# A graph layer with a mixer and routed experts: the front part in two-tile steps, degrees from the edge runs, layer one's node products beside the mixer's output

**Trace summary.** How to read it: one execution, slowest core, us unless ns; L and a number is a source line. 1 busy time by engine, 2 the same in 40 slices (tenths; PEclk the granted TensorE clock), 3 DMA queues, 4 the chain that set the end, 5 groups by cost and what they waited for, 6 DMA issues and landing times. The chain is left out here.

```text
span 1023.4 us, 19733 instructions
## 1 busy us (share of the span) xinstructions
PE 836.2 (82%) x6563; PEld 549.6 (54%) x6564; DVE 587.8 (57%) x1082; ACT 354.1 (35%) x798; POOL 207.5 (20%) x205
## 2 busy tenths in 40 slices
PE   0357667698899999999999999582599999999920
PEld 0234445354344444444444445481599999999920
DVE  7977986555474224222151235878467777777706
ACT  0434644723120112101021123290255656555510
POOL 6104333000000010001000111100244444444310
PEclk9977776999899999999999999855699999999965
DMA  9000000000000000000000332741111111111108
GB/s 290 12 1 1 1 1 1 1 1 2 1 1 0 0 1 1 1 0 0 1 0 2 119 126 83 264 167 42 27 47 46 46 46 51 41 51 43 39 25 293
DMA packets 35194, 47.90 MB, mean 47 GB/s; under 512 B 5690, under 2 KB 29748, under 8 KB 35028
## 3 DMA queue, kind: packets, MB, share of 16 engines
q1 hardware_dynamic: 27776, 34.82, 10.1%
q0 software_dynamic: 4544, 12.20, 3.8%
q10 hardware_dynamic: 2836, 0.38, 0.3%
HBM read 36.44 MB, written 10.95 MB: 46 GB/s over the span
## 5 line engine op out<-in xcount | busy, mean ns | idle before, releaser
L1137 PE MATMUL ps<-mem 128*128 128x128 f16 (+3 forms) x1376 | 332.2, 267 | 13.0 <-DVE mem L914 4.4
L1138 PE MATMUL ps<-mem 128*128 128x128 f16 (+3 forms) x1376 | 333.9, 267 | 0.0
L1139 PE MATMUL ps<-mem 128*128 128x128 f16 (+3 forms) x1376 | 333.1, 266 | 0.0
L1329 PE MATMUL ps<-mem 128*128 (+1 forms) x1200 | 255.4, 374 | 0.0
L1329 PEld LDWEIGHTS ps<-mem 128*128 128x128 f16 x1200 | 117.4, 98 | 135.6
L1137 PEld LDWEIGHTS ps<-mem 128*128 128x128 f16 (+1 forms) x1376 | 135.9, 99 | 56.6 <-issue 13.5
L1138 PEld LDWEIGHTS ps<-mem 128*128 128x128 f16 (+1 forms) x1376 | 135.9, 99 | 34.9 <-issue 1.6
L1139 PEld LDWEIGHTS ps<-mem 128*128 128x128 f16 (+1 forms) x1376 | 136.2, 99 | 33.7 <-issue 2.2
L753 DVE TENSOR_TENSOR mem<-ps,mem 128x512 f32 (+2 forms) x30 | 19.0, 674 | 205.5 <-PE ps L1329 205.5
L1117 ACT ACTIVATE mem<-ps,mem 128x128 f32<-128x128 f32 x352 | 95.5, 383 | 110.2 <-PE ps L1139 110.2
L459 POOL TENSOR_TENSOR mem<-mem 128x512 f32<-128x512 f32 (+1 forms) x30 | 38.0, 1284 | 334.0 <-ACT mem L1068 334.0
(11 more groups left out here) (244 smaller groups left out, 841.5 us busy)
## 6 DMA issues: line engine op xcount, KB each, us to landing
mem<-L_ffn_W SPq DMA_DIRECT2D x16, 1024.0 KB, 7.6
mem<-yrows SPq DMA_DIRECT2D x8, 512.0 KB, 7.3
xrows<-mem SPq DMA_DIRECT2D x5, 512.0 KB, 9.0
out<-mem SPq DMA_DIRECT2D x4, 512.0 KB
mem<-x SPq DMA_DIRECT2D x2, 768.0 KB, 5.5
mem<-L_gnn_W SPq DMA_DIRECT2D x3, 512.0 KB, 9.6
mem<-L_gnn_Wf SPq DMA_DIRECT2D x4, 256.0 KB, 10.1
mem<-L_ffn_b SPq DMA_DIRECT2D x1, 1024.0 KB, 4.7
```

The source lines that it names most:

```text
L1137: pe.matmul(out_, w_hi, x_hi, start=first, stop=False)
L1138: pe.matmul(out_, w_hi, x_lo, start=False, stop=False)
L1139: return pe.matmul(out_, w_lo, x_hi, start=False, stop=last)
L1329: ins = pe.matmul(ps[:, bass.ds(2 * (c % 2) + f, 1), 0:n], g_[:, s_, f * P:(f + 1) * P], at[:, bass.ds(c * NT + s_, 1), 0:n], start=s_ == ...
```

**Starting point.**

| | before |
|---|---|
| median of 3 runs | 1024.41 us |
| profiled execution, its own time | 1025.2 us |
| its span in the trace | 1023.4 us |
| TensorE busy | 836.2 us (82%) |
| VectorE busy | 587.8 us (57%) |
| ScalarE busy | 354.1 us (35%) |
| GpSimd busy | 207.5 us (20%) |
| mean granted TensorE clock | 0.903 |

**Task.**

```
xn = layernorm(x)                                # x: 2500 nodes x 256
# three edge convolutions over 42500 sorted edges
h = xn; xs = [xn]
for W, b in layers:                              # m = [h_dst, h_src - h_dst] @ W + b
    s = segment_sum(m, dst); cnt = segment_sum(ones, dst)
    h = relu(s / max(cnt, 1)); xs.append(h)
gnn = concat(xs) @ Wf + bf
# mixer: 8 heads of 32
q, k, v = split(xn @ w_qkv + b_qkv)
k = ln(k) * kln_g + kln_b;  v = ln(v) * vln_g + vln_b
out = q @ (k.T @ v / 2500)                       # per head
mix = gelu((out + xn) @ w1 + b1) @ w2 + b2 + xn
x = x + gnn + mix
x = x + experts(layernorm(x))                    # 8 experts, the best 2 for each node
```

**Modification.** Setup: the weights of keys and values are centred and split first, ScalarE normalises half of the tiles, and the other weights' splits move into the loop over keys and values. Keys and values take ten steps of two tiles instead of five of four; their bias comes in as a product (`sel` with `brow`), their squares and their normalised values are read from PSUM, and K's scale and shift are applied to the finished head matrices, for which a product of ones with V is added. The degrees come from the relative targets of the runs (`rel_t`, `deg_hot`), five products. The second matrix of the mixer and layer one's node products share a tile of PSUM per step; two barriers are met only if the edges are unsorted, and layer one sums the first chunk's neighbours ahead of the degrees.

```diff
 # VectorE, keys and values
-            for b in range(NT // 4):
-                g0 = sum(G_BATCH) * b
-                v.wait_ge(S("kv"), b + 1)
...
-                for t in range(4):
-                    ins = v.scalar_tensor_tensor(kv_z[:, t], ps[:, t, :], 1.0 / WS, bias_kv, ALU.mult, ALU.add)
-                ins.then_inc(S("kv_z"), 1)
...
+            variances(0)
+            hot(0)
+            for j in range(NKV):
+                normalise(j)
+                hot(2 * j + 1)
+                if j + 1 < NKV:
+                    variances(j + 1)
+                weight_low(j)
+                if j + 1 < NKV:
+                    hot(2 * j + 2)
+            weight_low(NKV)
 # TensorE, keys and values
+            def keys_values(j):
+                if j >= 2:
+                    pe.wait_ge(S("kn"), j - 1)
+                for t in range(2):
+                    o, bank = (2 * j + t) * P, 2 * (j % 2) + t
+                    for k in range(KD):
+                        three(ps[:, bank, :], ht_hi[:, k, o:o + P], ht_lo[:, k, o:o + P], wkv_hi[:, k], wkv_lo[:, k], k == 0, False)
+                    ins = pe.matmul(ps[:, bank, :], sel[0:33, :], brow[0:33, :], start=False, stop=True)
+                ins.then_inc(S("kv"), 1)
+            def moments(j):
+                pe.wait_ge(S("kn"), j + 1)
+                for t in range(2):
...
+                    for G in range(KD):
+                        pe.matmul(ps[:, 4 + G, 0:P + 1], row[:, G * P:(G + 1) * P], row[:, D + G * (P + 1):D + (G + 1) * (P + 1)], start=first, stop=last and G == 1)
+                    ins = pe.matmul(ps[:, 4, P + 1:3 * (P + 1)], ones[0:n, :], row[:, D:D + 2 * (P + 1)], start=False, stop=last)
+                ins.then_inc(S("kv_used"), 1)
...
+            for j in range(NKV):
+                sums(2 * j)
+                moments(j)
+                sums(2 * j + 1)
+                if j + 2 < NKV:
+                    keys_values(j + 2)
 # GpSimd
-            for b in range(NT // 4):
-                pool.wait_ge(S("kn"), b + 1)
...
-                    ins = pool.tensor_tensor(k3, k3, gbkv[:, 0:1, :].to_broadcast([P, HEADS, HC]), ALU.mult)
...
-                    ins = pool.tensor_tensor(k3, k3, gbkv[:, 1:2, :].to_broadcast([P, HEADS, HC]), ALU.add)
-                ins.then_inc(S("k_ready"), 1)
-            barrier(pool)
 # VectorE, head matrices
+            v.tensor_scalar(kvt, kvt, cols[:, 106:107], None, ALU.mult)
+            step(v.tensor_scalar(row_b, row_b, cols[:, 107:108], None, ALU.mult))
+            step(v.tensor_tensor(kvt, kvt, row_b, ALU.add))
 # TensorE, the mixer's output and layer one's node products
             for t in range(NT):
-                if t >= 3:
-                    pe.wait_ge(S("mix_acc"), t - 2)
...
+                bank, n = ps[:, BANK[t % 4]], slice(t * P, (t + 1) * P)
+                pe.wait_ge(S("h1_lo"), 2 * (t // 4) + 2)
+                pe.wait_ge(S("g_lo"), t + 1)
                 for k in range(KD):
+                    wbh, wbl = (w[:, 0, k].rearrange("p w d -> p (w d)") for w in (wbf_hi, wbf_lo))
+                    three(bank, ht_hi[:, k, n], ht_lo[:, k, n], wbh, wbl, k == 0, False)
+                for k in range(KD):
+                    three(bank[:, D:2 * D], h1_hi[:, t, k], h1_lo[:, t, k], w2_hi[:, k], w2_lo[:, k], False, False)
+                pe.matmul(bank[:, D:2 * D], sel[0:34, :], bout16[0:34, :], start=False, stop=True).then_inc(S("g"), 1)
                 if t % 2:
-                    sums(OUT0 + G_OUT * (t // 2), G_OUT)
-                if t in (5, 9, 13):
-                    degrees((t - 5) // 4)
...
+                    sums(HOT_G + t // 2)
...
-            degrees(3)
-            degrees(4)
-            barrier(pe)
 # TensorE, layer one
+                if l == 0:
+                    pe.wait_ge(S("grp_free"), NU)
+                    neighbours(0, 512)
+                    pe.wait_ge(S("deg_hot"), 1)
+                    for c in range(NC):
+                        pe.matmul(ps[:, DEG_BANK[c], :].rearrange("p (k j d) -> p k j d", j=2, d=GW), onesq,
+                                  deg_hot[:, 64 * c:64 * (c + 1)].rearrange("p k d j -> p k j d"), start=True, stop=True).then_inc(S("deg"), 1)
+                    pe.wait_ge(S("rcnt"), 1)
+                    own(0, 512)
+                    pe.wait_ge(S("rcnt"), NC)
+                with pe.Fori(1 if l == 0 else 0, NC - 1) as c:
+                    own(c, 512)
+                    neighbours(c, 512)
```

More of the change, by code:

```diff
@@ L127, in build @@
         C_B = RC_B + 15360
-        key_t, lo_t = (view(C_B + 2720 + 768 + 2 * NG * i, [NG], F16) for i in range(2))
+        key_t, lo_t, rel_t = (view(C_B + 2720 + 768 + 2 * NG * i, [NG], F16) for i in range(3))
+        sel = view(C_B + 2720 + 768 + 6 * NG, [P], F16)
+        deg_hot = view(RC_B, [NG // 2, GW, 2], F16)
+        deg_tmp = view(RC_B + 10240, [512], F16)
         R_B0 = C_B + 2720
@@ L288, in build @@
         X_PARTS = ((0, 6), (6, 13), (13, NT - 1))
[L289 to L298, removed]
+        DEG_BANK = (4, 2, 3, 6, 7)
+        X_BANK = (2, 3, 0, 1)
+        NKV = NT // 2
+        HOT_FOLD = 2 * NKV
+        HOT_H1 = HOT_FOLD + 3
+        HOT_G = HOT_H1 + NC
+        HOT_LAST = HOT_G + NT // 2
+        NHOT = NG // BG
+        assert HOT_LAST <= NHOT
+        assert SETS * HOT_H1 < 3 * UC and SETS * HOT_G <= 4 * UC
         BANK = (2, 3, 0, 1)
@@ L564, in _ @@
[L564 to L574, removed]
+            v.tensor_scalar(msum, msum, 1.0 / HC, None, ALU.mult)
@@ new lines, in _ @@
+            v.scalar_tensor_tensor(nmr, mv[:, :, 0], -1.0, rstd, ALU.mult, ALU.mult).then_inc(S("norm"), 1)
+            v.tensor_scalar(std, rstd, 1.0, None, ALU.add).then_inc(S("norm"), 1)
+            for c in range(NC):
+                for t in (4 * c, 4 * c + 1):
+                    ins = v.tensor_scalar(xn[:, t, :], acc[:, t, :], mv[:, t, 0:1], rstd[:, t:t + 1], ALU.subtract, ALU.mult)
+                ins.then_inc(S("xn"), 1)
+            v.wait_ge(S("norm"), 2)
+            for k in range(KD):
+                for s_ in range(2):
+                    ins = v.tensor_tensor(wkvc[:, k, s_ * 256:(s_ + 1) * 256].rearrange("p (h c) -> p h c", c=HC),
+                                          wqkv[:, k].rearrange("p (h s c) -> p h s c", s=3, c=HC)[:, :, 1 + s_, :],
+                                          msum[:, k, 8 * s_:8 * s_ + 8].rearrange("p (h o) -> p h o", o=1).to_broadcast([P, HEADS, HC]), ALU.subtract)
@@ L577, in _ @@
                                 ht_hi[:, k, c * 512:(c + 1) * 512], ALU.subtract).then_inc(S("xt_lo"), 1)
-            v.wait_ge(S("w_lo"), 1)
+            for i in range(4):
+                x_low(i)
+            v.wait_ge(S("wkv_hi"), 1)
+            v.scalar_tensor_tensor(wkv_lo, wkvc, WS, wkv_hi, ALU.mult, ALU.subtract)
+            v.wait_ge(S("bias_hi"), 2)
+            v.scalar_tensor_tensor(brow[32:33, :], bias_kv[32:33, :], WS, brow[32:33, :], ALU.mult, ALU.subtract)
+            v.scalar_tensor_tensor(bout16[32:34, :], bout[32:34, :], WS, bout16[32:34, :], ALU.mult, ALU.subtract).then_inc(S("wkv_lo"), 1)
+            for i in range(4, 8):
+                x_low(i)
             v.wait_ge(S("win_in"), 2 * 16 * NC)
@@ L592, in _ @@
[L592 to L612, removed]
-            ins.then_inc(S("wqT_in"), 1)
-            v.wait_ge(S("keysT"), 1)
-            v.tensor_scalar(key_t[:, 0:512], ps[:, 4, :], 1.0 / (32 * P), None, ALU.mult)
-            v.tensor_scalar(key_t[:, 512:NG], ps[:, 6, 0:P], 1.0 / (32 * P), None, ALU.mult)
@@ L655, in _, with hot @@
-            hots(FOLD0, G_FOLD[0])
-            v.wait_ge(S("kv_used"), NT // 4)
+            for i in range(8, 2 * NC):
+                x_low(i)
+            v.sem_inc(S("g_lo"), 4)
+            v.sem_inc(S("f3_acc"), 4)
+            v.sem_inc(S("h_lo"), 4)
+            v.sem_inc(S("pre"), 2)
+            def hot(b):
+                if b >= 2:
+                    v.wait_ge(S("grp_sum"), SETS * (b - 1))
+                lo_b, key_b = (t[:, BG * b:BG * (b + 1)].rearrange("p (k o j) -> p k o j", o=1, j=2) for t in (lo_t, key_t))
+                v.tensor_tensor(src_hot[b % 2], iota_p.rearrange("p (o n) j -> p o n j", o=1).to_broadcast([P, BG // 2, P, 2]),
+                                lo_b.to_broadcast([P, BG // 2, P, 2]), ALU.is_equal)
+                v.tensor_tensor(key_hot[b % 2], iota_key.rearrange("p (o n) j -> p o n j", o=1).to_broadcast([P, BG // 2, KEYS, 2]),
+                                key_b.to_broadcast([P, BG // 2, KEYS, 2]), ALU.is_equal).then_inc(S("hot"), 1)
@@ L676, in _ @@
             ins.then_inc(S("mT_in"), 1)
-            hots(FOLD0 + sum(G_FOLD[:2]), G_FOLD[2])
+            hot(HOT_FOLD + 2)
             v.wait_ge(S("m1_hi"), 1)
@@ L689, in _ @@
                 if t % 2 == 0:
-                    hots(OUT0 + G_OUT * (t // 2), G_OUT)
-                v.wait_ge(S("mix_out"), t + 1)
```

(167 more changed lines are left out.)

345 lines of the change are left out of this document (174 added, 171 removed).

**Effect.** The edit saved 4.7% of the run time.

The changed kernel takes 976.39 us, the median of 4 runs (975.61 to 978.04), against 1024.97 us beside it. The ratio is 0.9525, with a 95% interval of 0.9506 to 0.9544.

What follows compares the result with a forecast made beforehand. TensorE was taken to be busy without gaps after about 300 us, so an earlier start of layer one's neighbour sums would count. 14 + 5 + 26 - 10 = 35, rounded up to 36 for lighter count steps: 988 us, range 976 to 1003.

Steps and rivals of the forecast that it cites:

- The earlier start: Setup: moved weight splits and shared normalising bring the first count products some 13 to 15 us earlier, 14 in the sum.
- Keys and values: Key-value stage: copy and GpSimd's scale and shift go, added product fits into 35 us of TensorE idleness; 5 us gain.
- the new product of ones with V: Key-value stage: as wide as two present products, so about the 18.0 us of the moment products once more on TensorE.
- The strongest way to a loss: Key-value stage: square to normalising in series at low clock, 13 us a pair, stage 130 us, whole about 1027 us.
- Degrees, barriers and the start of layer one: Before and in layer one's start: 26 us gained from degrees and barriers together, less 6 and 2 us given back.
- the barriers: Ahead of layer one: part of the 20 us around the two barriers goes, within 26 us together with the degrees.
- The part given back: Layer one's start: degrees follow the first neighbour sums, costing about 6 us for reading counts and 2 us for the reciprocal.
- the reading of the counts: Layer one's start: counts must be read from PSUM before TensorE goes on, about 6 us lost.
- the reciprocal: Layer one's start: the 16.14 us reciprocal ends after the second chunk's neighbour sums, about 2 us lost.
- Head matrices: Head-matrix stage: the longer chain costs 2 us.
- busy without gaps after the front part: After about 300 us: TensorE is busy without gaps, so time saved earlier reaches the end.

**Why the time fell, and where the forecast was too small.**

The forecast was 988 us (976 to 1003), and the kernel took 976.39 us, at the range's lower end. There are two main causes. Five products instead of 100 make the degrees: with the 100 put back, the kernel took 999.67 us, 23.3 more. And keys and values go through in steps of two tiles with a second pair in hand: that stage is 14.7 us shorter, and without the pair in hand the kernel took 1026.33 us, as much as before the change. The direction and most sizes of the forecast were right; one term was three times too small, and two others came out right for reasons that were partly wrong. In the order of the kernel:

**The earlier start: forecast 14 us, measured 13.4.** The first count product came at 53.76 us instead of 67.16. The two pieces of work that the forecast named, eleven weight splits (7.9 us) moved out of the setup and half of the normalising (4.4 of 8.7 us) given to ScalarE, add up to 12.3 us, so the 14 had no row for the rest. And the first of them earns almost nothing: with the splits put back ahead, the counts began 7.0 us later, the key-value stage was 5.3 us shorter, and the kernel took 978.99 us, 2.6 more. In the changed kernel the last of the moved splits holds up VectorE by 4.00 us at the end of the stage, and TensorE behind it by 3.65. That part of the 13.4 us was lent by the next stage, so the agreement is partly luck. The other 6.4 us weren't taken apart; VectorE's normalising fell from 8.7 to 3.6 us.

**Keys and values: forecast 5 us, measured 14.7. This is the step that failed.** The forecast charged the new product of ones with V 18.0 us, from the rate at which the moment products (K with V, summed over the nodes) ran in the kernel before, and let it eat up TensorE's idle time. It took 13.4 us, and beside it the bias products, which the forecast left out, were new (6.2 us in the stage); yet TensorE's busy time in the stage rose by 2.3 us only, from 67.88 to 70.20. The rate was the mistake: it came from a stage at a clock of 0.71, where TensorE was idle for 32.4 of 100.24 us. In the changed kernel it is idle for 15.4 of 85.55 us, the clock is at 0.90, and the same 80 moment products take 14.5 us instead of 18.0. The moments alone took 1.80 us a pair before (18.0 over ten pairs); moments and ones together take 1.84 us in a full stretch of the changed kernel. A smaller part is that 16 count products fewer lie in the stage (336 for 352). Without the splits that the stage has taken over, it is 80.21 us long, 20 us shorter than before.

What fills TensorE is the arrangement, not one piece of work taken away. With the copy of K and V alone taken out of the kernel before, that kernel took 1038.59 us instead of 1025.64: TensorE's waiting moved to ScalarE's queue, and the bias products, which replace the copy's addition, came on top. With GpSimd's work on K alone left out, it took 1026.91 us. With the copy put back into the changed kernel, it took 983.67 us, 7.3 more, and the stage 90.22 us, so 10.0 of the 14.7 us don't need the copy gone. And with keys and values multiplied one pair later, and ScalarE's and VectorE's work on them moved back accordingly, it took 1026.33 us: a pair then takes 13.43 instead of 7.94 us, and the stage 136.14 us.

The kernel before had a step in hand too: it multiplied K and V of the second four tiles (from 74.65 us) before the moments of the first (89.74 us), with the copy emptying PSUM between. So the lead isn't new; the small steps keep it with a second pair of PSUM banks, and without it they are worse than large ones. How much of the gain is the smaller step and how much the second pair of banks wasn't separated. The strongest way to a loss that the forecast named, squares, variances and normalising in series with the products at the low clock, was 13 us a pair, a stage of 130 us and a total of 1027 us. That is what the kernel without the lead shows; the lead, with the order of ScalarE's and VectorE's work that goes with it, is why it didn't come about in the changed one.

**Degrees, barriers and the start of layer one: forecast 18 us net, measured 16.8.** From the mixer's output to the second chunk's neighbour sums it was 114.22 us before (94.36 + 19.86) and is 97.44 (66.11 + 31.33). Most of it is the degree products: with 100 in place of five in the changed kernel, they stood on TensorE for 21.75 us instead of 1.24, and the kernel took 23.3 us more. The forecast's other source, the barriers, gave nothing on the net: TensorE was idle for 8.6 us of the whole stretch before and for 12.7 us in the changed kernel, so all of the gain is busy time (105.6 us before, 84.7 after). The wait of 3.28 us around the barriers went, but waits of 1.68 us for one-hots and of 1.91 us ahead of the first neighbour sums stand there now. The barriers weren't tried by themselves.

The part given back was forecast at 8 us and measured 8.9 (31.33 - 19.86, less the 2.6 us of the first chunk's own part, which stood in the stage ahead before). Its parts were others than the forecast's: the reading of the counts, charged 6 us, cost waits of 1.38 and 2.54 us; the reciprocal of 16.15 us, charged 2 us, ends 6.1 us before the second chunk's sums (283.88 against 272.56 + 17.43 = 289.99 us) and costs nothing. Not charged was the lower clock behind the short waits: the first chunk's sums took 19.28 us instead of 17.43, and the second chunk's own part 4.28 us (268.28 to 272.56) instead of 2.6. The five products themselves are 1.24 us of it. That the sum came out near is luck in part.

**Head matrices: forecast 2 us longer, measured 0.8.** The three more steps on VectorE, which were the forecast's reason, stand ahead of the first head-matrix product, so they lie in the key-value stage: the chain from the sums to that product takes 3.63 us (135.62 to 139.25) instead of 1.73 (165.62 to 167.35), 1.9 longer. The 0.8 us go with a clock of 0.64 instead of 0.80. The mixer's first matrix, forecast unchanged, took 1.6 us less.

The forecast also took TensorE to be busy without gaps after the front part. It is busy for 616.0 of the last 702.6 us (618.3 of 705.2 before); what matters here is that this part kept its length within 2.5 us, so the time saved ahead did reach the end.

The sum of measured terms is 13.4 + 14.7 - 0.8 + 1.6 + 16.8 + 2.5 = 48.2 us of span; the last 2.5 lie in unchanged code, which took between 702.6 and 705.2 us in the traces. Of the 12.2 us that the forecast of 36 missed, 9.7 are the key-value stage.

**What to carry to other kernels.**

A product's duration read in a stage where TensorE often waits belongs to that stage's clock: when a change also fills the waits, price added products at the rate of a dense stage, and credit the old ones with the difference. Before crediting a removed copy or a freed engine, ask which queue the next piece of work then stands in; what kept TensorE fed here was a step of products in hand, in accumulators of their own. Work moved from a setup into a loop is only lent if the loop's last step has to wait for it.

**What was not expected of the hardware.**

How much a short idle time can cost through the clock. In the kernel with keys and values one pair later, a wait of 2.74 us, with one of some 0.7 us behind it, in every pair went with a granted clock of 0.73 over 136.14 us, and moments and ones of a pair took 3.60 us. In the changed kernel a pair in mid-stage has no wait over 0.4 us, and they take 1.84 us (64.22 to 66.06), half; of the two levels, 1.2 and 2.4 GHz, they run on the higher. The page "TensorE: Matmul & The Clock Gate" of the Trainium skill (section "What's actually happening") has it that the lower clock is the default and that activity releases it, and these two kernels, with the same products in them, agree.
